# Window attention inside a transformer tower: units given out by TensorE time, probabilities divided ahead of the value product, values in four column strips

## The edit

The probabilities are divided by their sum on VectorE (a reduction, a reciprocal and a product for each pair of windows) before they are transposed. The value product takes the values as the stationary operand, 32 columns wide, and writes four strips of 32 output partitions, so that its output is already channels by tokens; VectorE selects the rows that belong to each window with a table of ones and zeros, and the transpose of the output is gone. The two value units of a row become one, and the one unit of the value projection becomes two. The output bias is added to the input instead of standing in the projection's weights. Units are given to the segments and steps by a table of TensorE times, with at most one TensorE unit in a step except at the end of a segment.

```diff
@@ -354,13 +354,13 @@
-VW = 2 * SD + 2
+VW = 2 * SD
...
@@ -389,16 +389,14 @@
     for r in range(ROWS):
         n, more, last = r0 + r, r + 1 < ROWS, r > 0
         slots.append([("w_xt", n)])
-        if last:
-            slots.append([("w_ot", n - 1)])
         slots.append([("w_qk", n)] + [("w_centre", n + 1)] * more)
         if last:
             slots.append([("w_pr", n - 1), ("w_store", n - 1)] + [("w_load", n + 3)] * (r + 3 < ROWS))
-        slots.append([("w_v", n)] + [("w_square", n + 1)] * more)
-        slots += [[("w_sc", n, 0)], [("w_sc", n, 1)], [("w_sc", n, 2), ("w_exp", n, 0)], [("w_sc", n, 3)],
-                  [("w_pt", n, 0), ("w_exp", n, 1)], [("w_pt", n, 1)] + [("w_scale", n + 1)] * more, [("w_pv", n, 0)],
-                  [("w_pt", n, 2)], [("w_pt", n, 3)], [("w_pv", n, 1)]]
-    return slots + [[], [("w_ot", n)], [], [("w_pr", n), ("w_store", n)], []]
+        slots += [[("w_v", n, 0)], [("w_v", n, 1)] + [("w_square", n + 1)] * more]
+        slots += [[("w_sc", n, 0)], [("w_sc", n, 1)], [("w_sc", n, 2), ("w_exp", n, 0)], [("w_sc", n, 3), ("w_norm", n, 0)],
+                  [("w_exp", n, 1), ("w_norm", n, 1)], [("w_pt", n, 0)], [("w_pt", n, 1), ("w_norm", n, 2)], [("w_pt", n, 2), ("w_norm", n, 3)],
+                  [("w_pt", n, 3)] + [("w_scale", n + 1)] * more, [("w_pv", n)]]
+    return slots + [[], [("w_pr", n), ("w_store", n)], []]
 
 
 def mlp_slots(b, layer):
...
@@ -461,6 +459,16 @@
     return slots
 
 
+COST = {"p_mm": 0.84, "w_xt": 0.55, "w_qk": 1.01, "w_v": 0.6, "w_sc": 0.86, "w_pt": 0.59, "w_pv": 1.0, "w_pr": 1.07,
+        "m_xt": 0.53, "m_up": 0.95, "m_down": 1.65, "m_back": 0.41, "xt": 0.56, "qkv": 0.82, "turn": 0.4, "ot": 0.53, "proj": 0.56}
+QUIET = 0.4
+
+
+def cost(slot):
+
+    return sum(COST[e[0]] for e in slot if e[0] in COST) or QUIET
+
+
 def front_shares():
...
@@ -469,11 +477,14 @@
     for b in range(1, B):
         slots = front_slots(b)
         span = [s for s in range(HG * (b - 1) - 1, HG * (b - 1) + HG - 1) if s >= 0]
-        own = [len(beside_slots(s)) for s in span]
-        level = (len(slots) + sum(own)) / len(span)
+        own = [sum(map(cost, beside_slots(s))) for s in span]
+        level = (sum(map(cost, slots)) + sum(own)) / len(span)
         at = 0
         for n, s in enumerate(span):
-            to = len(slots) if n == len(span) - 1 else at + max(round(level - own[n]), 0)
+            to, room = at, level - own[n]
+            while to < len(slots) and (n == len(span) - 1 or room > cost(slots[to]) / 2):
+                room -= cost(slots[to])
+                to += 1
             shares[s] = slots[at:to]
             at = to
     return shares
...
@@ -504,8 +516,14 @@
                     events.append(("sums", s * BLOCKS + qb - 1))
                 if t >= 2:
                     at += 1
-                    while taken < at * total // of:
+                    busy = False
+                    while taken < total and (at == of or spent + cost(mixed[taken]) / 2 <= whole * at / of):
+                        banked = any(e[0] in COST for e in mixed[taken])
+                        if banked and busy and at < of:
+                            break
+                        busy = busy or banked
                         events += mixed[taken]
+                        spent += cost(mixed[taken])
                         taken += 1
                 events.append(("weigh", s, qb, t))
         assert taken == total
...
@@ -895,6 +915,8 @@
                     centred(w_x[n % 4][:, :, :], w_xs[:, :, :], w_mean[:, :])
 
                 def w_square(n):
+                    layer = place(n)[1]
+                    steps.link(vec.tensor_tensor(w_x[n % 4][:, :, :], w_x[n % 4][:, :, :], bo[layer][:, :].unsqueeze(1).to_broadcast([P, PAIRS, C]), ALU.add))
                     squared(w_xs[:, :, :], sq[:, :, :], w_var[:, :], w_var_ready)
 
                 def w_scale(n):
...
@@ -916,13 +938,13 @@
                         vec.tensor_scalar(qs[rows, :, h, :], got[rows, 0, :, :], float(SD) ** -0.5, None, ALU.mult)
                     vec.tensor_copy(k_sb[:, :, :], got[:, 1, :, :]).then_inc(side_out, 1)
 
-                def w_v(n):
-                    u = number["w_v", n]
+                def w_v(n, i):
+                    u = number["w_v", n, i]
                     dve.wait_ge(side_ready, START + u + 1)
                     for e in range(2):
                         rows = slice(SLOT * e, SLOT * (e + 1))
-                        got = bank(u)[rows, :].rearrange("p (w a two d) -> p (w a) two d", w=8, a=HP, two=2)[:, :, e, :]
-                        ins = vec.tensor_copy(v2[rows, :, :, e * SD:(e + 1) * SD].rearrange("p w a d -> p (w a) d"), got)
+                        got = bank(u)[rows, 0:4 * C].rearrange("p (q w a two d) -> p q w a two d", q=2, w=2, a=HP, two=2)[:, :, :, :, e, :]
+                        ins = vec.tensor_copy(v2[rows, 2 * i:2 * i + 2, :, :, e * SD:(e + 1) * SD].rearrange("p q a w d -> p q w a d"), got)
                     ins.then_inc(side_out, 1)
 
                 def w_sc(n, p):
...
@@ -942,24 +964,18 @@
                     dve.wait_ge(side_ready, START + u + 1)
                     vec.tensor_copy(pt[p][:, :, :].rearrange("p a t -> p (a t)"), bank(u)).then_inc(side_out, 1)
 
-                def w_pv(n, i):
-                    u = number["w_pv", n, i]
+                def w_norm(n, p):
+                    at = pr[:, p, :, 0:NW]
+                    dve.wait_ge(w_exp_ready, START + 2 * n + p // 2 + 1)
+                    steps.link(vec.reduce_sum(den[:, p, :], at, AX.X))
+                    steps.link(vec.reciprocal(den[:, p, :], den[:, p, :]))
+                    vec.tensor_tensor(at, at, bcast(den[:, p, :], NW), ALU.mult).then_inc(w_norm_ready, 1)
+
+                def w_pv(n):
+                    u = number["w_pv", n]
                     dve.wait_ge(side_ready, START + u + 1)
-                    got = bank(u)[:, 0:8 * 2 * VW].rearrange("p (n h v) -> p n h v", h=2, v=VW)
-                    own = [(slice(SLOT * h, SLOT * (h + 1)), h) for h in range(2)]
-                    for rows, h in own:
-                        ins = vec.reciprocal(rden[rows, :, :], got[rows, :, h, 2 * SD:VW])
-                    steps.link(ins)
-                    to = on[:, 2 * i:2 * i + 2, :].rearrange("p w (a two d) -> p (w a) two d", two=2, d=SD)
-                    for rows, h in own:
-                        for e in range(2):
-                            ins = vec.tensor_tensor(to[rows, :, e, :], got[rows, :, h, e * SD:(e + 1) * SD], bcast(rden[rows, :, e], SD), ALU.mult)
-                    ins.then_inc(side_out, 1)
-
-                def w_ot_(n):
-                    u = number["w_ot", n]
-                    dve.wait_ge(side_ready, START + u + 1)
-                    vec.tensor_copy(w_ot[0:C, :, :].rearrange("c w t -> c (w t)"), bank(u)[0:C, :]).then_inc(side_out, 1)
+                    vec.tensor_tensor(w_ot[:, :, :], bank(u).rearrange("c (w t) -> c w t", t=P), own[:, :].unsqueeze(1).to_broadcast([P, PAIRS, P]),
+                                      ALU.mult).then_inc(side_out, 1)
 
                 def w_pr(n):
                     u = number["w_pr", n]
...
@@ -1240,13 +1256,13 @@
                                         w_ht[:, :, SLOT * h:SLOT * (h + 1)], start=True, stop=True)
                     ins.then_inc(side_ready, 1)
 
-                def w_v(n):
-                    layer, u = place(n)[1], number["w_v", n]
+                def w_v(n, i):
+                    layer, u = place(n)[1], number["w_v", n, i]
                     pe.wait_ge(side_out, START + max(room(u), out_of("w_xt", n)))
                     pe.sem_inc(taken, 1)
-                    for w in range(8):
+                    for w in range(4 * i, 4 * i + 4):
                         for h in range(2):
-                            ins = mm.matmul(bank(u)[SLOT * h:SLOT * (h + 1), w * C:(w + 1) * C],
+                            ins = mm.matmul(bank(u)[SLOT * h:SLOT * (h + 1), w % 4 * C:(w % 4 + 1) * C],
                                             w_ht[:, w // 2, SLOT * (w % 2):SLOT * (w % 2) + SLOT], wv[layer][:, :], start=True, stop=True)
                     ins.then_inc(side_ready, 1)
...
@@ -1260,34 +1276,26 @@
 
                 def w_pt(n, p):
                     u = number["w_pt", n, p]
-                    pe.wait_ge(w_exp_ready, START + 2 * n + p // 2 + 1)
+                    pe.wait_ge(w_norm_ready, START + PAIRS * n + p + 1)
                     pe.wait_ge(side_out, START + room(u))
                     pe.sem_inc(taken, 1)
                     for h in range(HP):
                         ins = mm.transpose(bank(u)[:, h * P:(h + 1) * P], pr[:, p, 2 * h:2 * h + 2, :].rearrange("p h j -> p (h j)"), ident[:, :])
                     ins.then_inc(side_ready, 1)
 
-                def w_pv(n, i):
-                    u = number["w_pv", n, i]
```

(57 more changed lines are left out.)

## The computation

```python
xw = _window_partition(h)
qkv = (xw @ p['qkv_w'].T + p['qkv_b']).reshape(B_, N, 3, NH, HD).transpose(2, 0, 3, 1, 4)
q, k, v = (qkv[0], qkv[1], qkv[2])
attn = jnp.einsum('bhnd,bhmd->bhnm', q * SCALE, k)
attn = attn + p['rpb'][rpi].transpose(2, 0, 1)[None]
attn = jax.nn.softmax(attn, axis=-1)
o = jnp.einsum('bhnm,bhmd->bhnd', attn, v).transpose(0, 2, 1, 3).reshape(B_, N, C)
o = o @ p['proj_w'].T + p['proj_b']
```

## Baseline

| | |
|---|---|
| time, median of 3 | 15618.97 us |
| profiled execution, its time / its span | 15629.59 us / 15627.6 us |
| TensorE matmuls busy | 13134.9 us (84%) |
| ScalarE busy | 11607.5 us (74%) |
| VectorE busy | 6033.3 us (39%) |
| exponentials of the attention over all tokens | 9326.9 us, 11200 instructions |

### Profiler output for the unedited kernel

The page is one execution under the profiler, slowest core; times in us unless marked ns, Lnnn a source line. Parts: engine busy times, 40 slices in busy tenths (PEclk is TensorE's granted clock), DMA queues, the critical chain, the costliest instruction groups (busy, mean ns, idle before and its releaser), DMA issues. The chain is left out here.

```text
span 15627.6 us, 281386 instructions
## 1 busy us (share of the span) xinstructions
PE 13134.9 (84%) x106722; PEld 4548.7 (29%) x106722; DVE 6033.3 (39%) x14367; ACT 11607.5 (74%) x14568; POOL 1010.0 (6%) x1112
## 2 busy tenths in 40 slices
PE   5689999989989998998999899887767678677788
PEld 3432232323323232332323233211123333332222
DVE  5554443434334343443434434210022322326666
ACT  0088889898898989889888888999966567552222
POOL 1110000000000000000000000000000000000000
PEclk7699999999999999999999999999978788788888
DMA  0000000000000000000000000000000000000000
GB/s 16 13 8 9 11 9 8 6 10 10 7 12 8 8 6 12 8 7 12 8 8 5 12 7 7 10 5 1 1 11 16 12 10 10 16 17 13 12 12 6
DMA packets 518771, 148.72 MB, mean 10 GB/s; under 512 B 513427, under 2 KB 517054, under 8 KB 517462
## 3 DMA queue, kind: packets, MB, share of 16 engines
q1 hardware_dynamic: 439654, 111.24, 3.3%
q10 hardware_dynamic: 77808, 19.54, 0.6%
HBM read 71.92 MB, written 59.04 MB: 8 GB/s over the span
## 5 line engine op out<-in xcount | busy, mean ns | idle before, releaser
L1487 ACT ACTIVATE probs<-ring 128x898 f32<-128x898 f32 (+1 forms) x11200 | 9326.9, 944 | 1045.7 <-PE ring L1438 1021.0
L1422 PE MATMUL acc<-probs,v 128*5 128x449 f32 x44800 | 5357.3, 547 | 752.5 <-ACT probs L1487 676.7
L1438 PE MATMUL ring<-qt,kt 32*128 32x449 bf16 (+1 forms) x22400 | 2259.6, 362 | 155.5 <-ACT probs L1487 147.2
L1438 PEld LDWEIGHTS ring<-qt,kt 32*128 32x128 bf16 (+1 forms) x22400 | 636.0, 91 | 4553.2 <-ACT probs L1487 3738.4
L308 ACT ACTIVATE ca_probs<-ca_ring 128x1024 f32<-128x1024 f32 (+3 forms) x1744 | 1307.0, 805 | 119.7 <-PE ca_ring L275 39.2
L1422 PEld LDWEIGHTS acc<-probs,v 128*5 128x5 f32 x44800 | 709.8, 85 | 2173.5 <-issue 2107.4
L2188 ACT ACTIVATE moe_gate<-moe_ps_a 128x512 f32<-128x512 f32 (+1 forms) x616 | 339.6, 551 | 928.0 <-PE moe_ps_w L2149 928.0
L272 PE MATMUL ca_ring<-ca_qkt 128*128 128x512 bf16 (+3 forms) x3488 | 756.6, 329 | 29.7 <-ACT ca_probs L308 19.8
L242 PE MATMUL ca_acc<-ca_probs,ca_v 128*17 128x512 f32 (+3 forms) x6976 | 732.2, 491 | 9.3 <-ACT ca_probs L308 4.7
L822 POOL TENSOR_TENSOR arena<-arena,hm 128x392 f32<-128x392 f32 x512 | 438.2, 886 | 4358.0 <-DVE arena L917 4316.0
L2148 PE MATMUL moe_ps_a<-moe_f,moe_w_whole 64*128 64x512 f32 (+1 forms) x1232 | 664.6, 621 | 29.0 <-DVE moe_hid L2079 23.2
(11 more groups left out here) (344 smaller groups left out, 12762.1 us busy)
## 6 DMA issues: line engine op xcount, KB each, us to landing
w_x<-tokens SPq DMA_DIRECT2D x512, 12.2 KB
tokens<-arena SPq DMA_DIRECT2D x512, 12.2 KB
w_x<-padded SPq DMA_DIRECT2D x512, 12.2 KB
padded<-arena SPq DMA_DIRECT2D x512, 12.2 KB
x<-seq SPq DMA_DIRECT2D x8, 800.0 KB, 5.2
ca_x<-seq SPq DMA_DIRECT2D x8, 800.0 KB, 5.6
ca_x_res<-seq SPq DMA_DIRECT2D x8, 800.0 KB, 7.2
x<-ca_y ACTq DMA_DIRECT2D x40, 160.0 KB, 2.2
```

Of the source, the lines that this page charges most:

```text
L1422: ins = mm.matmul(acc[32 * h:32 * h + D + 1, 0:WIDTHS[qb]], v[b % 2][0:keys_of(t), t, 4 * hg + h, :], probs[0:keys_of(t), h % 2, 0:WIDTHS[ ...
L1438: ins = mm.matmul(ring[0:keys_of(t), n % RING, h % 2, 0:WIDTHS[qb]], kt[s % 2][rows, t * P:t * P + keys_of(t)], qt[s % 2][rows, qb * WIDE: ...
L1487: sc.activation(pb[n % PROBS][0:keys_of(t), :, 0:width], ring[0:keys_of(t), n % RING, :, 0:width], ACT.Exp).then_inc(exp_done, 1)
```

## On the chip

Run time went down by 0.69%.

| | before | after |
|---|---|---|
| time, median | 15617.53 us (4 runs, 15604.46 to 15619.82) | 15497.67 us (4 runs, 15495.57 to 15516.2) |
| ratio to before | | 0.9931, 95% interval 0.9915 to 0.9947 |
| span of the profiled execution | 15627.6 us | 15495.4 us |
| first exponential of the loop starts | 804.2 us | 842.5 us |
| from there to the start of the last one | 10633.6 us | 10476.3 us |

The kernel is 120 us faster, a quarter of the 477 us that were forecast, and outside the range. The last two rows are the starts of the first and the last exponential of the attention over all tokens, and they split the result: the part ahead of the loop, with the window work of the first image, became 38 us longer, and the loop 157 us shorter.

The account below looks back on a forecast made before the run. The prediction held that TensorE and ScalarE, neither full, wait for each other in turns. Gains of 391 (strips), 90 (pacing) and 20 us (ahead of the loop), less 20 for waits, make 481 us: 15,140 us, between 14,930 and 15,350.

Parts of the forecast that it names:

- What bounds the stage: Stage mixing window work into the larger sequence's attention: TensorE and ScalarE wait in turns; ScalarE loses 941.6 us, 920.9 for scores.
- The strips: Window rows' value product: one four-strip unit, 1.09 us, saves 3.49 us per row, 391 us in loop; 20 us ahead.
- The divisions: Four per window row on VectorE, about 5 us, fit its spare time; transposes waiting for them cost 20 us.
- Giving units out by time: In the stage mixing in window work, pacing units by time spreads the load; 90 us allowed as gain.
- The other side: Slower, chance 0.05: division chain and single side bank delay most transposes, over 4 us per row; about 15,700 us.
- The likeliest case: Whole kernel faster, chance 0.93; predicted time 15,140 us, between 14,930 and 15,350.

## Review

### Why the prediction was wrong

The forecast was 15,140 us, 481 us less than before: 411 us gained by the value product in strips (391 in the loop over the keys, 20 in the window work ahead of it), 90 us gained by giving units out by TensorE time, and 20 us lost to waits for the divisions. The kernel took 15497.67 us, 120 us less than before. By the runs the strips gained 454 us, the divisions cost 269 us and the new pacing cost 74 us. So the divisions are 249 us of the miss and the pacing 164 us, and the strips gave 43 us more than forecast.

**What bounds the stage: right.** The prediction said that TensorE and ScalarE wait for each other in turns and that the long value units starve ScalarE. Between 1100 and 9800 us ScalarE idled 941.2 us before, 266.3 of them right behind the value units; after, 38.7 us of 794.9 stand behind them.

**The strips: right in mechanism; one term met, the other far too small.** The forecast was a value unit of 1.09 us instead of two of 1.98 us and no transpose of the output. The unit took 1.08 us in the timeline of the loop. With the division left out and units given out by count, the kernel took 15175.94 us, 454 us less than before. In the loop that was 371 us against a forecast of 391. The two are close, but this kernel also has the value projection in two shorter units and less work on VectorE, and no run parts these from the strips. Cutting the old value units in two, with the same matmuls, gave 65 us in the loop and 89 in all, so a shorter unit is a part of the gain. Ahead of the loop the gain was 91 us against a forecast of 20. There the granted clock was 0.64 before (from 120 to 290 us), a value unit took 3.60 us and the output's transposes 1.03 us, and the unit in strips took 1.94 us, 6.3 us less per row of windows, an estimate of 101 us over sixteen rows. That the sum for the strips came near its forecast of 411 us is partly luck.

The Trainium skill, page "TensorE: Matmul & The Clock Gate", section "Why this matters for your kernels", says that outputs put at partitions 32j each land in a column group of their own and run at the same time. The trace agrees with that rule: the 32 instructions of a value unit in strips, 128 columns each, last 284 ns each on average and stand in 1.08 us, 0.034 us for each, while four transposes of 128 columns each, which write all partitions, stand in 0.63 us, 0.16 us for each.

**The divisions: the step that failed, and the main cause of the measured outcome.** The prediction took VectorE's 798.02 busy us in 2000 as room for 5 us of divisions per row and took off 20 us for waits. The size of the work was right (0.55, 0.20 and 0.57 us, four times a row, 5.3 us); its price was not. With the division left out, all else as after, the kernel took 15229.0 us instead of 15497.67: the division costs 269 us. Two things were missed.

First, in the loop it is for the most part not VectorE's load that counts, but that TensorE's next instruction in order waits for VectorE: copy the last pair's transposes out, then sum, reciprocal and product of the next pair. TensorE idled 157.1 us ahead of these transposes where it had idled 16.8, and behind them ScalarE 145.6 where it had idled 24.0. With the division's work kept but read by nothing, so that no transpose waited for it, the kernel took 15328.55 us: in the loop 124 of the 154 us came back. The prediction saw that a transpose waits for its division but did not look at where the slot lists put it. The third and fourth pair's divisions stand behind the copy of the pair before, one slot ahead of their reader, though their exponentials had ended 5.85 and 9.36 us (medians) before the sum starts, and 133.4 of the 167.7 us of this idle time in the whole loop lie ahead of these two pairs. So the wait belongs in the main to the order and not to the division as such. No run moved the divisions to earlier slots; what that would give back is not shown.

Second, ahead of the loop there is no work but the window work to fill such waits. From 120 to 290 us TensorE idled 72.6 us ahead of the transposes until VectorE had divided, where before it had idled 19.6 us, for ScalarE. VectorE was busy 112.60 us of these 170 before and 123.07 after, while TensorE fell from 125.57 to 90.34: the saving was TensorE's, and the chain through VectorE set the pace. The granted clock was 0.60 there after and 0.64 before, and these transposes took 425 ns instead of 362, 7 us more in this stretch, so a small part of the loss is the slower clock. The part ahead of the loop was forecast 20 us shorter and became 38 us longer; without the division it was 92 us shorter. With the division's work kept but not waited for by the transposes, 59 of these 130 us came back; whether the other 71 are VectorE's work or the waits that had to be added to keep its buffers safe is open.

The Trainium skill, page "Perfetto Trace Analysis", section "Optimization Strategy", says to look for the gaps on the engine in question and for the instruction whose semaphore ends them. Done for the transposes after, this names the division: 152.1 of 157.1 us.

**Giving units out by time: the sign was wrong.** The prediction allowed 90 us of gain, without a reason for the size. With the division and the strips kept and the units given out by count again, the kernel took 15424.09 us, 74 us less than with the pacing by time; without the division the pacing cost 53 us (15229.0 against 15175.94). It does what it is for behind the output projection and the value projection: ScalarE's idle time behind them fell from 107.8 to 66.0 us together. But behind the transposes that follow each block of queries, the MLP transposes, the patch products and the probability transposes it rose from 216.9 to 331.7. With only the shares of the segments put back to count, the loop was 35 us shorter of the 93 that the pacing cost in it (15492.74 us in all); the other 58 lie in the placing inside a segment. That the table of times counts TensorE alone, and so puts units closer to VectorE's work than counting slots did, is argued from those waits and not shown.

**The other side.** The kernel did not become slower, but the rival named for it, a division chain that makes TensorE wait at the transposes, is the mechanism that ate most of the gain. Its condition, over 4 us per row, was not met: TensorE idled 157.1 us over 108 rows, 1.5 us per row. The likeliest case should have held a share of it.

### What to carry to other kernels

Before a unit is made to wait for a new step on another engine, look in the timeline at the time between its last input and its own start, not at that engine's busy share: here 1.3 us of work a pair, on a VectorE that was 40% busy, cost 154 us in the loop, and 124 of them went when the wait went. Look also at where the new step stands in the order of its own engine: two of the four divisions had their input ready for 5.85 and 9.36 us (medians) and stood just ahead of their reader. To put such a step right behind its input is what the trace suggests; no run here tried it. The 454 us of the strips come from a kernel without a division; the fastest kernel here that divides is the one with units given out by count, 15424.09 us. And a schedule that evens out one engine's time should be tried by itself: bundled with a good change, its loss of 74 us was hidden.

### What the runs showed that was not expected

- The two losses make each other larger, by 21 us, or 33 us by the figures of the loop. The division cost 269 us with units given out by time and 248 us with units by count (154 and 121 us in the loop); the pacing cost 74 us with the division and 53 us without it (93 and 60 us in the loop). The kernel with the strips alone ran beside one of before that took 15629.52 us, the others beside 15614.17 us, so the figures of the loop are the safer ones.
- Cutting the old value units in two, with the same matmuls, gave 89 us (15614.17 to 15525.66); ScalarE's idle time behind one unit fell from 1.26 us (266.3 over 212 units) to 0.40 us (170.0 over 424), so the loss isn't proportional to a unit's length.
- The code behind the loop, the same in all kernels, took between 4176.6 and 4209.4 us.
